# Routing ahead of the first feed-forward in five uneven steps, and 71 tiles of tokens

## The edit

The four batches of 8 tiles become five steps of 4, 4, 8, 8 and 8. The first three are routed ahead of the first feed-forward tile. The last two are routed inside the loop of tiles: their logits are kept in SBUF, and exponentials, ranks and slots come between the tiles. The first part of the list rests on the first three steps, with another rounding bound. The normalisation ahead of the feed-forward is done by ScalarE with a scale and a shift. ScalarE, not SyncE, issues the zeroing of the ends of the experts' regions for the first feed-forward. The number of tiles is 71 in both feed-forwards instead of 72. In the early part the three exponentials come after transposes 3, 5 and 9 and the three ranks after 4, 7 and 10.

```diff
-RB = 4
-RT = ALLT // RB
-RP = RT // 2
+SIZES = (4, 4, 8, 8, 8)
+RB = len(SIZES)
+RT = max(SIZES)
+FROM = tuple(sum(SIZES[:r]) for r in range(RB + 1))
+PAIRS = ALLT // 2
...
-MT = -(-((TOPK * B * S + E * (P - 1)) // P) // UNROLL) * UNROLL
+MT = TOPK * B * S // P + E - 1
...
+RANKS_AT, GAPS_AT = (4, 7, 10), (3, 5, 9)
...
@@ SyncE: loads of the feed-forward tiles
                 for i in range(MT):
+                    if f == 0 and i == 8:
+                        sp.wait_ge(*scattered(3))
...
-                    if i == (16, 24)[f]:
+                    if i == (22, 24)[f]:
                         tile_list(f, 1)
...
@@ TensorE
+            def late_route(i):
+
+                if i in (4, 12):
+                    ranks(3 + i // 8, RT, ln_ps)
...
+            for q in range(PAIRS):
                 ln_transpose(q, xn_all[2 * q:2 * q + 2])
                 if q >= 1:
-                    router(q - 1, (q - 1) % 2, banks[(q - 1) // RP], 2 * E * ((q - 1) % RP))
-                if q > RP and q % RP == 1:
-                    ranks(q // RP - 1, RT, banks[q // RP - 1])
-            router(q, q % 2, banks[RB - 1], 2 * E * (RP - 1))
-            ranks(RB - 1, RT, banks[RB - 1])
+                    early_router(q - 1)
+                if q in RANKS_AT:
+                    r = RANKS_AT.index(q)
+                    ranks(r, SIZES[r], banks[early_banks[r]])
+            early_router(PAIRS - 1)
             ffn_tiles(0)
...
@@ ScalarE
+            def norm_pair(q):
+
+                r = max(r for r in range(RB) if FROM[r] <= 2 * q)
+                act.wait_ge(rstd_done, r + 1)
+                act.wait_ge(s_x[q // 2], 16)
+                for t in (2 * q, 2 * q + 1):
+                    last = nc.scalar.activation(xn_all[t], rows(t // TILES, t % TILES * D, D), ACT.Identity, bias=shift_all[:, t:t + 1],
+                                                scale=rstd_all[:, t:t + 1])
+                last.then_inc(xn_done, 1)
...
+                    if f == 0 and i in (2, 10):
+                        gap(3 + i // 8, RT)
+                    if f == 0 and 15 <= i < 15 + E:
+                        zero_end(i - 15)
...
             act.wait_ge(s_const, 16 * 5)
-            for q in range(RB * RP):
+            norm_pair(0)
+            norm_pair(1)
+            for q in range(PAIRS):
                 xnt_copy(q, q % 2, *([(logits_done, q - 1)] if q >= 2 else []))
-                if q > RP and q % RP == 1:
-                    gap(q // RP - 1, RT)
-                if q >= RB * RP - E + 1:
-                    split_ffn(0, (q - (RB * RP - E + 1),))
-            split_ffn(0, (E - 1,))
-            gap(RB - 1, RT)
+                if q + 2 < PAIRS:
+                    norm_pair(q + 2)
+                if q in GAPS_AT:
+                    gap(GAPS_AT.index(q), SIZES[GAPS_AT.index(q)])
+                if q >= PAIRS - E:
+                    split_ffn(0, (q - (PAIRS - E),))
             ffn_tiles(0)
...
@@ VectorE
+            def late_route(i):
+
+                r = 3 + i // 8
+                if i in (0, 8):
+                    topk_a(r, RT, late_lg[r - 3])
+                if i in (1, 9):
+                    topk_i(r, RT)
+                if i in (3, 11):
+                    topk_b(r, RT, FROM[r])
+                if i in (5, 13):
+                    slots_out(r, RT, FROM[r], ln_ps)
+                if i == 14:
+                    ends_out(0)
+                if i in (16, 17, 18):
+                    (list_need, list_prefix, list_out)[i - 16](0, 1)
...
-            batch_stats(0)
-            batch_norm(0)
-            batch_stats(1)
-            batch_stats(2)
-            batch_norm(1)
-            batch_route(0)
-            batch_norm(2)
-            batch_stats(3)
-            batch_route(1)
-            batch_norm(3)
-            batch_route(2)
-            list_need(0, 0)
-            list_prefix(0, 0)
-            list_out(0, 0)
-            batch_route(3)
-            ends_out(0)
-            split(0, FFN_AT[0], FFN_CHUNK, [(c, c) for c in range(E)])
-            ffn_tiles(0)
...
+            early_stats(0)
+            early_stats(1)
+            early_stats(2)
+            early_stats(3)
+            early_choice(0)
+            early_slots(0)
+            early_choice(1)
+            early_stats(4)
+            early_slots(1)
+            early_choice(2)
+            early_slots(2)
+            list_need(0, 0)
+            list_prefix(0, 0)
+            list_out(0, 0)
+            split(0, FFN_AT[0], FFN_CHUNK, [(c, c) for c in range(4)])
+            keep_logits(0)
+            split(0, FFN_AT[0], FFN_CHUNK, [(c, c) for c in range(4, 7)])
+            keep_logits(1)
+            split(0, FFN_AT[0], FFN_CHUNK, [(7, 7)])
+            ffn_tiles(0)
```

More of the change, by code:

```diff
@@ L46 @@
 ALLT = G * TILES
-RB = 4
-RT = ALLT // RB
-RP = RT // 2
+SIZES = (4, 4, 8, 8, 8)
[3 more added lines that the diff above has]
+PAIRS = ALLT // 2
+PART_FROM = (0, 2, 3, RB + B * S // 512 - 1)
 HC = FH // 2
@@ L54 @@
 UNROLL = 4
-MT = -(-((TOPK * B * S + E * (P - 1)) // P) // UNROLL) * UNROLL
+MT = TOPK * B * S // P + E - 1
+LISTED = -(-MT // UNROLL) * UNROLL
 FIRST = (24, 32)
@@ L86 @@
 SPARE_AT = VO_AT + VO_COLS + GT
-NEED_LEVELS = (((range(1, 3),), (range(1, 5, 3),)),
+NEED_LEVELS = (((range(2, 4),), (range(1, 6, 4),)),
                ((range(4, 8, 3),), (range(4, 7, 2), range(7, 9))))
@@ L145, in la_pair @@
 def la_pair(m):
-    return RB * RP if isinstance(m, int) and m == 0 else 4 * m + RB * RP - 2
+    return PAIRS if isinstance(m, int) and m == 0 else 4 * m + PAIRS - 2
 def la_call(m):
@@ L159, in lr_pair @@
 def lr_pair(g):
-    return 4 * g + RB * RP + (2 if isinstance(g, int) and g == G - 1 else 4)
+    return 4 * g + PAIRS + (2 if isinstance(g, int) and g == G - 1 else 4)
 def macaron(nc, x, ffn_w, qk_w, vo_w, router_w, ident_c, rank_c, mask_c, iota_c, out):
@@ L222, in macaron @@
         list_i = sb("list_i", [P, 2, 2], I32)
-        tab_row = sb("tab_row", [P, MT], I32)
-        tab_w = sb("tab_w", [P, MT], I32)
+        tab_row = sb("tab_row", [P, LISTED], I32)
+        tab_w = sb("tab_w", [P, LISTED], I32)
         tab_end = sb("tab_end", [P, E], I32)
@@ L246, in macaron @@
         rstd_all = area[:, 3840:3840 + ALLT]
+        shift_all = area[:, 3872:3872 + ALLT]
+        late_lg = [area[:, 3904 + i * RT * E:3904 + (i + 1) * RT * E] for i in range(2)]
+        early_banks = (0, 1, 2, 5, 6)
         first_at = [area[:, 2752 + i * D:2752 + (i + 1) * D] for i in range(4)]
@@ L295, in macaron @@
         s_zero, end_done = sem("s_zero"), sem("end_done")
-        s_scatter = [sem(f"s_scatter{i}") for i in range(3)]
+        shift_step, late_done = sem("shift_step"), sem("late_done")
+        s_scatter = [sem(f"s_scatter{i}") for i in range(len(PART_FROM))]
         list_step, s_list = sem("list_step"), sem("s_list")
@@ L331, in route_at @@
         def route_at(r):
-            return r * route_steps(RT) if isinstance(r, int) and r < RB else RB * route_steps(RT) + (r - RB) * route_steps(TILES)
+            return sum(route_steps(n) for n in SIZES[:r]) + max(0, r - RB) * route_steps(TILES)
         def routed_pairs(r):
-            return r * RP if isinstance(r, int) and r < RB else RB * RP + 2 * (r - RB)
+            return FROM[r] // 2 if r < RB else PAIRS + 2 * (r - RB)
         def stored(engine, f, count):
@@ L352, in half_scattered @@
             part = scatter_part(r)
-            pairs = routed_pairs(r) - (0, routed_pairs(2), routed_pairs(RB + G - 1))[part]
+            pairs = routed_pairs(r) - routed_pairs(PART_FROM[part])
             return s_scatter[part], 16 * (2 * 2 * pairs + TILES)
         def scatter_part(r):
-            return 0 if r < 2 else 1 if r < RB + G - 1 else 2
+            return max(i for i, r0 in enumerate(PART_FROM) if r0 <= r)
         def scattered(r):
-            pairs = routed_pairs(r) - (0, routed_pairs(2), routed_pairs(RB + G - 1))[scatter_part(r - 1)]
+            pairs = routed_pairs(r) - routed_pairs(PART_FROM[scatter_part(r - 1)])
             return s_scatter[scatter_part(r - 1)], 16 * 2 * 2 * pairs
@@ L387, in tile_list @@
                 sp.wait_ge(list_step, list_at(f, ph) + list_steps(f, ph))
-                i0, n = ph * FIRST[f], (FIRST[f], MT - FIRST[f])[ph]
+                i0, n = ph * FIRST[f], (FIRST[f], LISTED - FIRST[f])[ph]
                 for c, tab in enumerate((tab_row, tab_w)):
@@ L398, in rows_of, with zero_end @@
                 return [sp.snap(r, min_val=0, max_val=SPARE) for r in four]
-            def zero_end(f, e):
+            def zero_end(e):
                 end = sp.value_load(tab_end[0:1, e:e + 1], min_val=0, max_val=E * REGION - P)
[L403 to L406, removed]
+                sp.dma_start(x_carry[bass.ds(end, P), :].rearrange("p (a d) -> p a d", a=2), zero_row).then_inc(s_zero, 16)
             def load_rows(f, i, row):
@@ L432, in ffn_tiles @@
                     load_rows(f, i, at[i])
[L433 to L437, removed]
```

(116 more changed lines are left out.)

## The computation

```python
x = x + 0.5 * ffn(layernorm(x))      # 8 experts, 2 per token
x = x + attention(layernorm(x))      # 16 heads of 128
x = x + 0.5 * ffn(layernorm(x))      # the same weights

# ffn
logits = h @ router_w.T                          # T x 8
vals, idx = top_k(softmax(logits), 2); vals /= vals.sum(-1)
# per expert:
gate, up = split(h @ gup.T)                      # 176 each
out += cw[:, None] * ((silu(gate) * up) @ dp.T)
```

## Where the time went without the edit

| what | value |
|---|---|
| time, median of 3 | 1639.17 us (1638.95 to 1639.52) |
| the profiled execution | 1644.57 us, span 1642.4 us |
| TensorE matmuls busy | 1548.1 us, 94% |
| VectorE busy | 1016.2 us, 62% |
| ScalarE busy | 783.3 us, 48% |
| GpSimd busy | 597.7 us, 36% |
| TensorE's granted clock, mean | 0.987 |

### Profiler output for the unedited kernel

The page is one execution under the profiler, slowest core; times in us unless marked ns, Lnnn a source line. Parts: engine busy times, 40 slices in busy tenths (PEclk is TensorE's granted clock), DMA queues, the critical chain, the costliest instruction groups (busy, mean ns, idle before and its releaser), DMA issues.

```text
span 1642.4 us, 32650 instructions
## 1 busy us (share of the span) xinstructions
PE 1548.1 (94%) x10304; PEld 1422.8 (87%) x10304; DVE 1016.2 (62%) x3519; ACT 783.3 (48%) x2213; POOL 597.7 (36%) x896
## 2 busy tenths in 40 slices
PE   5489998999999999999999999999999999979995
PEld 5479997988998899899889988998998898868995
DVE  6766774665556556555656555565656556657776
ACT  1345555545444444444444444444444445435653
POOL 2776101322323332433233343324333321325466
PEclk9999999999999999999999999999999999979998
DMA  7294542000000000000000000000000001125477
GB/s 247 97 302 139 152 121 109 25 3 1 14 14 14 14 21 8 24 11 21 8 20 14 14 17 11 23 5 27 14 14 14 29 31 32 38 88 143 142 239 249
DMA packets 70878, 102.95 MB, mean 63 GB/s; under 512 B 9148, under 2 KB 58172, under 8 KB 70716
## 3 DMA queue, kind: packets, MB, share of 16 engines
q1 hardware_dynamic: 35580, 44.16, 9.1%
q0 software_dynamic: 12672, 34.69, 6.2%
q10 hardware_dynamic: 22464, 22.02, 4.0%
HBM read 58.56 MB, written 42.28 MB: 61 GB/s over the span
## 4 chain that ended last, share of the span: by engine, by line
PE 83%; DVE 7%; issue 4%; ACT 3%; DMA 2%; POOL 1%; ACTq 0%; SPq 0%; DVEq 0%; POOLq 0%
PE bank L480 18%; PE bank L481 18%; PE bank L482 18%; PE bank L645 6%; PE bank L663 6%; PE bank L652 5%; PE bank L644 3%; PE bank L664 3%; PE bank L530 2%; PE bank L560 2%; PE bank L503 1%; PE bank L493 1%; ACT area L900 1%; DVE wall_lo L991 1%; POOL area L1563 1%
## 5 line engine op out<-in xcount | busy, mean ns | idle before, releaser
L1563 POOL TENSOR_TENSOR area<-area,rsum 128x128 f32<-128x128 f32 (+1 forms) x512 | 248.6, 505 | 792.5 <-DVE rsum L1341 792.5
L762 ACT ACTIVATE area<-bank 128x512 f32<-128x512 f32 (+1 forms) x456 | 255.6, 562 | 391.7 <-PE bank L482 211.5
L480 PE MATMUL bank<-wall_hi,xhi 128*128 128x256 f32 (+2 forms) x1088 | 356.2, 327 | 10.3 <-DVE xlo L1214 9.8
L900 ACT ACTIVATE area<-area,nmax 128x128 f32<-128x128 f32 (+1 forms) x512 | 228.4, 447 | 259.0 <-DVE nmax L1335 258.7
L1347 DVE COPY area<-bank 128x384 f32<-128x384 f32 x256 | 142.5, 557 | 308.4 <-PE bank L652 307.5
L481 PE MATMUL bank<-wall_lo,xhi 128*128 128x256 f32 (+2 forms) x1088 | 321.8, 296 | 0.0
L482 PE MATMUL bank<-wall_hi,xlo 128*128 128x256 f32 (+2 forms) x1088 | 318.8, 293 | 0.0
L1335 DVE CUSTOM_DVE_ANT_0 area<-bank,causal 128x128 f32<-128x128 f32 (+1 forms) x512 | 162.7, 355 | 104.4 <-PE bank L645 99.3
L480 PEld LDWEIGHTS bank<-wall_hi,xhi 128*128 128x128 f32 (+1 forms) x1088 | 206.8, 190 | 16.8 <-issue 15.1
L480 PE MATMUL bank<-xhi,wall_hi 128*128 128x512 f32 x512 | 213.6, 417 | 2.5 <-DVE xlo L1318 2.5
L481 PEld LDWEIGHTS bank<-wall_lo,xhi 128*128 128x128 f32 (+1 forms) x1088 | 209.1, 192 | 0.2
(11 more groups left out here) (168 smaller groups left out, 2885.5 us busy)
## 6 DMA issues: line engine op xcount, KB each, us to landing
lo_plain<-ffn_w_dram SPq DMA_DIRECT2D x16, 608.0 KB, 7.7
lo_plain<-x_carry SPq DMA_DIRECT2D x72, 129.0 KB, 2.5
area<-x_slots SPq DMA_DIRECT2D x72, 128.0 KB
y_rows<-area ACTq DMA_DIRECT2D x36, 256.0 KB
hi_plain<-y_tokens ACTq DMA_DIRECT2D x12, 512.0 KB, 6.6
resid<-x_dram SPq DMA_DIRECT2D x8, 512.0 KB, 7.7
lo_plain<-qk_w_dram SPq DMA_DIRECT2D x8, 512.0 KB
out_dram<-resid ACTq DMA_DIRECT2D x8, 512.0 KB, 5.8
```

Of the source, the lines that this page charges most:

```text
L480: mm(out_, a_hi, b_hi, start=start, stop=False, **kw)
L762: copy = lambda o, i: nc.scalar.activation(o, i, ACT.Copy)
L900: nc.scalar.activation(prob[b][:, cs], prob[b][:, cs], ACT.Exp, bias=nmax[:, b, i:i + 1], scale=-1.0, accum_out=psum_e[:, b, i:i + 1]).the ...
L1563: p.tensor_tensor(prob[b][:, cs], prob[b][:, cs], rsum[:, b, i:i + 1].to_broadcast([P, w]), ALU.mult).then_inc(norm_done, 1)
```

## On the chip

Faster: a run takes 0.89% less time than it did.

The changed kernel took 1625.30 us in the median of 4 runs (1624.42 to 1626.28), the kernel before 1639.35 us in runs beside it. The ratio is 0.9911, with a 95% interval of 0.9894 to 0.9929: 14 us, or 0.9%, faster.

What follows compares the result with a forecast made beforehand. Ahead of the first feed-forward tiles the waits run mostly over VectorE; after that TensorE bounds the kernel. Sum: 1639.2 - 20.5 (first tile) - 4.2 (tile fewer) + 6 (late work) = about 1621 us, 8 times in 10 between 1612 and 1630.

Steps and rivals of the forecast that it cites:

- The normalisations: Ahead of the first feed-forward tile: 32 normalisations, 10.8 us, leave VectorE for ScalarE.
- the shorter routing ahead of the first tile: Fourth batch's routing leaves VectorE, 7.2 us; 16 tiles routed instead of 24, about 7 us, less about 3 us.
- VectorE's chain sets the first tile: Ahead of the first feed-forward: waits run mostly over VectorE; first tile at 64 us instead of 84.7, 20.5 us gained.
- its lower bound for TensorE: Ahead of the first tile: logits 27.4 us and transposes 17.5 us, about 45 us from 14.5 us; 61 us with ranks.
- One tile fewer saves 2.1 us in each feed-forward: In both feed-forwards: a tile is 16 TensorE instructions, 2.1 us at the steady rate, 4.2 us together.
- The late routing and the zeroing cost 6 us: Between first feed-forward tiles: two late routings and the list delay VectorE's tile work; with ScalarE's zeroing, 6 us more.
- The forecast's strongest way to a slower end: Late routings, zeroing and scatters hold each of the first 24 tiles over a microsecond, 30 us in all; end 1645 us.

## Looking back

### Why the prediction was right or wrong

The prediction said 1621 us, faster; measured were 1625.30 us against 1639.35, so 14 us of the 18 forecast. The main cause of the gain is the sooner start of the first feed-forward: its tile 0 (taken at ScalarE's tanh, as all tiles here) came at 64.0 us, in the second trace of the kernel before (1638.39 us) at 88.7 us: 24.7 us. The normalisations bear on that start: with them back on VectorE alone the first tile began 12.5 us later and the kernel took 1637.57 us, though 5.2 us of wait for a scale from GpSimd, which that run's order added, are mixed into it. What the shorter routing ahead of the first tile gave is argued and not shown alone: no run put it back.

That the total is off by 4 us only is in part luck. The start gave 4.2 us more than forecast, the late part cost 6.2 us more, and the tile taken away gave 1.0 us instead of 4.2.

- **VectorE's chain sets the first tile, which comes at 64 us (forecast 20.5 us gained).** Right that VectorE's subtractions stand last, too small in size: 24.7 us. The first tile was transposed at 60.1 us, in the two traces of before at 85.7 and 84.8 us; the forecast counted from 84.7, where the subtractions end. What put the forecast at 64 was its lower bound for TensorE: 45 us of logits and transposes from 14.5 us on, 61 us with the ranks, and one or two subtractions behind. TensorE in fact began at 12.7 us, was done at 54.7 and waited 5.4 us for VectorE. The 45 us had been added up from the busy times of two groups of matmuls, 27.4 and 17.5 us; on the chain of waits the eight logit matmuls and four transposes of a pair of tiles take 1.51 and 0.95 us, so the sixteen pairs take 39.4 us. TensorE's work was still on the chain up to 40.2 us, VectorE's from there.
- **One tile fewer saves 2.1 us in each feed-forward (forecast 4.2 us).** Right for the first: from tile 70 to attention took 1.9 us less. Wrong for the second, which in the changed kernel took 0.9 us more from its tile 0 to the end, with one tile fewer; in the traces of six variants of the changed kernel, also with 71 tiles, it took 0.3 to 1.3 us less than before. From its tile 70 to the end it took 20.5 us before and 20.4 us changed, whether or not another tile followed. The last load of results waits for the least number of tiles that is surely enough, and the code of before already put that at 71 of its 72. In the second trace of before the chain leaves GpSimd at the scatter that was issued at 1621.88 us, and the one of tile 72, at 1624.03 us, is not on it. The tile that was taken away did not hold the end. Tile 70 of the second feed-forward came 1.1 us later behind its tile 0 than before, by a delay around tiles 20 to 24 that the traces of the other kernels don't show (tile 24 at 61.7 us behind tile 0 here, at 58.5 to 60.1 in all others); its cause is open.
- **The late routing and the zeroing cost 6 us.** This step failed, in place and in size. The forecast laid the cost on chains of small operations between the tiles. By tile 14, with both late choices, ranks and slots done, the changed kernel was 1.6 us ahead of the pace of before (31.7 against 33.3 us). The cost was 12.2 us by tile 24 and stood after that: 13.8 us between tiles 14 and 24, less the 1.6. For 6.30 us of it TensorE stood waiting for the load of tile 24. Tiles 14 to 22 took 5.5 us more than before, and 2.0 us more went, beside the wait, between tiles 22 and 24, where TensorE's granted clock was 0.50 from 124 to 130 us, after its pause. ScalarE's issues of the zeroing are part of the 5.5: tiles 14 to 18 took 11.3 us in the changed kernel, 9.2 with the zeroing issued by SyncE, and 8.6 in the kernel before.

The forecast's sum overlooked a deadline. Tile 24 may be loaded only when every token has been scattered, the ends of the regions zeroed, and the second list written. GpSimd issued its last scatter at 117.9 us in the kernel before and at 118.2 us in the changed one: it runs 64 of them at 1.27 us each, and in the changed kernel it stood idle for 7.2 us (71.6 to 78.8 us) until the first late slots came. The start moved by 25 us, this end not at all, and the 20 us to spare at tile 24 were gone.

That it is more than one condition is shown by the variants. With the zeroing alone moved ahead, the scatters still landed at 121.1 us and the kernel took 1623.2 us. With the slots alone sooner, the zeroing held tile 24 for 6.3 us and the kernel took 1628.1 us. With both, no load was waited for, but tile 24 came 66.0 us behind tile 0 against 66.8 (1623.0 us): the sooner routing had stretched tiles 0 to 14 by 3.8 us, and tiles 14 to 18 took 14.5 us, in which ScalarE, issuing the zeroing between its own tile work, was once held 2.9 us by two of the issues. With the zeroing from SyncE instead and the slots sooner, tile 24 came at 63.5 us, held by the list and the load (1620.4 us); with the zeroing from SyncE alone it came at 63.4 us (1621.9 us). So of the 12.2 us no edit here gave back more than 3.4 us at tile 24, nor more than 5 us in time. Most of these differences are small beside the spread of the times: only for the run with SyncE's zeroing and the slots sooner, and for the one with the normalisations on VectorE, do the 95% intervals of the ratio lie apart from the changed kernel's. How the rest divides among the list's chain on VectorE, the lower clock and the conditions' order is not settled: no run took the late list away.

The forecast's strongest way to a slower end, over a microsecond on each of the first 24 tiles, named late routing, zeroing and scatters, and was half true: 12 us in place of its 30, and in ten tiles.

### What to carry to other kernels

When a stage is started sooner, list what its later parts wait for that does not move with it: here a queue of 64 scatters on GpSimd, whose end stayed at 118 us while its deadline came 25 us nearer. Compare for each such condition the time at which it is met with the time at which it will be needed, before pricing the instructions that are added. When several conditions meet at one point, moving one of them may give little, as here (2.1 us at most from the zeroing alone, none from the slots alone). And a DMA issued by a compute engine, with its address read from SBUF, costs that engine's pipeline the read of the address as well as the issue: 2.9 us for two of them here.

### What was unexpected of the hardware

Two DMA issues with addresses read from SBUF kept ScalarE from its tile work from 103.43 to 106.34 us, while the two issues proper took 0.69 and 0.56 us; the other 1.66 us are the reads of the addresses and the small steps around them. After TensorE's pause of 6.3 us the mean granted clock from 120 to 140 us was 0.83. A pause as long was not needed: in the first trace of the kernel before the clock fell to 0.50 (124 to 126 us) after TensorE had waited 1.66 us, with a mean of 0.91 over the same stretch, while in its second trace, after a wait of 1.29 us, it stayed at 1.00. Two profiled executions of the same kernel differed by 6.2 us (1644.57 and 1638.39 us), more than a third of the effect under study.
